# Bidirectional WKV recurrence: exponential factors from one difference by relus on ScalarE, the larger running maximum by TensorE and ScalarE, and the mixing arguments half a slot later

## The diff under test

The forward and backward decay and gain factors now come from one difference d = k - m (m the running maximum before the step) by GpSimd: ScalarE takes gain = exp(-relu(rate - d)) and decay = exp(-relu(d - rate)), so TensorE's `gain_arguments` falls away and ScalarE has two relus more. max(mf, mb) is taken by VectorE for 16 positions only; for the other 512 TensorE forms mb - mf in PSUM, ScalarE takes its relu (`lift`), and TensorE adds mf to it (`peak_sums`). `peaks_2` (the maximum with k + u) moves from the end of VectorE's round into the middle of the next one. GpSimd's mixing arguments move behind `divide`, and the own argument behind `weighted_back`.

```diff
-        rate = sb("rate", [P, 2, SLOTS])
+        rate = sb("rate", [P, 3, SLOTS])
...
+        bent = kvr_w[:].rearrange("p a n -> p (a n)").bitcast(F32)[:, 0:2 * T]
...
+        FEW = T - 512
...
@@ -443,17 +450,22 @@
             def own(j, par):
                 at_least(pool, num_summed, j)
+                pool.wait_ge(own_exp, j + 1)
                 nc.gpsimd.tensor_tensor(own_part, halves(mix[par])[:, 2], slot(v_all, j), ALU.mult).then_inc(own_num, 1)
-            def arguments(j, par):
-                pool.wait_ge(peak_step, j + 1)
+            def lead(j, par):
+                pool.wait_ge(env_ready, j + 1)
                 at_least(pool, sums_a_ready, j - 1)
-                nc.gpsimd.tensor_tensor(halves(decay[par]), excl(env[par]), incl(env[par]), ALU.subtract).then_inc(decay_arg, 1)
+                nc.gpsimd.tensor_tensor(halves(decay[par]), twice(slot(k_all, j)), excl(env[par]), ALU.subtract).then_inc(lead_ready, 1)
+            def mix_arguments(j, par):
                 at_least(pool, num_parts, j - 1)
                 at_least(pool, num_back, j - 1)
                 at_least(pool, den_parts, j - 1)
                 pool.wait_ge(peak_ready, j + 1)
                 nc.gpsimd.tensor_tensor(halves(mix[par])[:, 0:2], excl(env[par]), twice(peak[par]), ALU.subtract).then_inc(mix_arg, 1)
+            def own_argument(j, par):
                 at_least(pool, den_summed, j - 1)
                 at_least(pool, own_num, j - 1)
                 nc.gpsimd.tensor_tensor(halves(mix[par])[:, 2], slot(k_all, j), peak[par], ALU.subtract).then_inc(own_arg, 1)
@@ -470,16 +482,22 @@
             def wkv_round(j, par):
                 if j + 1 < SLOTS:
-                    arguments(j + 1, 1 - par)
+                    lead(j + 1, 1 - par)
                 weighted(j, par)
                 own(j, par)
                 if j:
                     divide(j - 1)
+                if j + 1 < SLOTS:
+                    mix_arguments(j + 1, 1 - par)
                 weighted_back(j, par)
+                if j + 1 < SLOTS:
+                    own_argument(j + 1, 1 - par)
             pool.wait_ge(k_stored, 2 + 2 * B)
             pool.wait_ge(v_stored, 2 + 2 * B)
-            arguments(0, 0)
+            lead(0, 0)
+            mix_arguments(0, 0)
+            own_argument(0, 0)
             wkv_schedule(wkv_round)
             divide(SLOTS - 1)
@@ -601,6 +619,8 @@
             for which, name in enumerate(("decay", "first")):
                 for at, n, tail_ in ((0, B, ""), (B, PAIRS, "_b")):
                     did(V.tensor_scalar(rate[:, which, at:at + n], vec(name + tail_).to_broadcast([P, n]), 1.0 / T, None, ALU.mult))
+            for at, n, tail_ in ((0, B, ""), (B, PAIRS, "_b")):
+                did(V.tensor_scalar(rate[:, 2, at:at + n], vec("decay" + tail_).to_broadcast([P, n]), -1.0 / T, None, ALU.mult))
             did(V.reciprocal(inverses[:, 0:G], aw1c))
             did(V.reciprocal(inverses[:, G:G + 2], col[:, COLS["alpha_w2"]:COLS["alpha_w2"] + 2]))
             settled()
@@ -704,19 +724,20 @@
                 wb = rate_psum[:, j:j + 1].to_broadcast([P, T])
                 at_least(dve, mix_arg, j - 1)
-                at_least(dve, gain_arg, j - 1)
                 V.tensor_tensor_scan(env[par][:, F0:F0 + T], wb, slot(k_all, j), NEG, ALU.add, ALU.max)
                 V.tensor_tensor_scan(env[par][:, B0:B0 + T][:, ::-1], wb, slot(k_all, j)[:, ::-1], NEG, ALU.add, ALU.max).then_inc(env_ready, 1)
             def peaks(j, par):
                 dve.wait_ge(env_ready, j + 1)
-                V.tensor_tensor(peak_psum, env[par][:, 0:T], env[par][:, T + 2:2 * T + 2], ALU.max).then_inc(peak_step, 1)
+                at_least(dve, peak_ready, j)
+                V.tensor_tensor(peak_psum[:, 0:FEW], env[par][:, 0:FEW], env[par][:, T + 2:T + 2 + FEW], ALU.max).then_inc(peak_step, 1)
             def peaks_2(j, par):
                 at_least(dve, own_arg, j - 1)
                 dve.wait_ge(peak_step, j + 1)
+                dve.wait_ge(peak_sum, j + 1)
                 V.scalar_tensor_tensor(peak[par], slot(k_all, j), rate[:, 1, j:j + 1], peak_psum, ALU.add, ALU.max).then_inc(peak_ready, 1)
             def sums_b(j, par):
@@ -763,12 +784,13 @@
                 sums_a_onward(j, par)
                 if j:
                     finish(j - 1, 1 - par)
+                if j + 1 < SLOTS:
+                    peaks_2(j + 1, 1 - par)
                 sums_a_back(j, par)
                 weighted(j, par)
                 if j + 2 < SLOTS:
                     maxima(j + 2, par)
                     peaks(j + 2, par)
-                    peaks_2(j + 2, par)
             def gate_y(s):
@@ -794,10 +816,11 @@
                 hold(dve, x2_ready, s.before + s.nt)
                 statistics(s, 0, stat2_step, stats2_ready, x1)
-            for j in range(2):
-                maxima(j, j)
-                peaks(j, j)
-                peaks_2(j, j)
+            maxima(0, 0)
+            peaks(0, 0)
+            maxima(1, 1)
+            peaks_2(0, 0)
+            peaks(1, 1)
             def start_mlps():
                 dve.wait_ge(y_ready, B + 1)
@@ -1066,19 +1089,33 @@
                 act.wait_ge(den_scaled, j + 1)
                 A.activation(near_one, near_one, ACT.Copy, bias=-2.0).then_inc(minus_two, 1)
+            def lift(j, par):
+                act.wait_ge(peak_gap, j + 1)
+                at_least(act, own_arg, j - 1)
+                A.activation(peak[par][:, FEW:T], peak_psum[:, FEW:T], ACT.Relu).then_inc(peak_lift, 1)
+            def bend_gains(j, par):
+                act.wait_ge(lead_ready, j + 1)
+                at_least(act, gain_exp, j)
+                A.activation(halves(bent), halves(decay[par]), ACT.Relu, bias=rate[:, 0, bass.ds(j, 1)], scale=-1.0).then_inc(gain_bent, 1)
+            def gains(j, par):
+                act.wait_ge(gain_bent, j + 1)
+                at_least(act, y_scaled, j - 1)
+                A.activation(incl(gain[par]), halves(bent), ACT.Exp, scale=-1.0).then_inc(gain_exp, 1)
             def decays(j, par):
-                act.wait_ge(decay_arg, j + 1)
-                A.activation(decay[par], decay[par], ACT.Exp, bias=rate[:, 0, bass.ds(j, 1)]).then_inc(decay_exp, 1)
+                act.wait_ge(gain_bent, j + 1)
+                A.activation(decay[par], decay[par], ACT.Relu, bias=rate[:, 2, bass.ds(j, 1)]).then_inc(decay_bent, 1)
+                act.wait_ge(decay_bent, j + 1)
+                A.activation(decay[par], decay[par], ACT.Exp, scale=-1.0).then_inc(decay_exp, 1)
             def mixes(j, par):
                 act.wait_ge(mix_arg, j + 1)
-                A.activation(mix[par][:, 0:2 * T], mix[par][:, 0:2 * T], ACT.Exp)
+                A.activation(mix[par][:, 0:2 * T], mix[par][:, 0:2 * T], ACT.Exp).then_inc(mix_exp, 1)
                 act.wait_ge(own_arg, j + 1)
-                A.activation(mix[par][:, 2 * T:3 * T], mix[par][:, 2 * T:3 * T], ACT.Exp, bias=rate[:, 1, bass.ds(j, 1)]).then_inc(mix_exp, 1)
-
-            def gains(j, par):
-                act.wait_ge(gain_arg, j + 1)
-                A.activation(incl(gain[par]), incl(gain[par]), ACT.Exp).then_inc(gain_exp, 1)
+                A.activation(mix[par][:, 2 * T:3 * T], mix[par][:, 2 * T:3 * T], ACT.Exp, bias=rate[:, 1, bass.ds(j, 1)]).then_inc(own_exp, 1)
             def invert(j, par):
@@ -1090,23 +1127,27 @@
                 A.activation(inverse, inverse, ACT.Exp, scale=-1.0).then_inc(inverse_ready, 1)
             def wkv_round(j, par):
-                if j + 1 < SLOTS:
-                    decays(j + 1, 1 - par)
                 if j:
                     invert(j - 1, 1 - par)
                 if j + 1 < SLOTS:
-                    mixes(j + 1, 1 - par)
+                    lift(j + 1, 1 - par)
+                    bend_gains(j + 1, 1 - par)
                 if j:
                     correction(j - 1)
                 if j + 1 < SLOTS:
                     gains(j + 1, 1 - par)
+                    decays(j + 1, 1 - par)
+                    mixes(j + 1, 1 - par)
             act.wait_ge(k_stored, 2 + 2 * B)
             act.wait_ge(projected, 1 + B)
             act.wait_ge(mlp_split, 4)
+            act.wait_ge(edges_ready, 15)
             act.preload_act_table_set("natural_log_exp_and_others")
+            lift(0, 0)
+            bend_gains(0, 0)
+            gains(0, 0)
             decays(0, 0)
-            gains(0, 0)
             mixes(0, 0)
             wkv_schedule(wkv_round)
             invert(SLOTS - 1, (SLOTS - 1) % 2)
@@ -1276,18 +1317,16 @@
             projection_schedule(projection_round)
-            def gain_arguments(j, par):
-
+            def peak_sums(j, par):
+                ahead, behind = env[par][:, FEW:T], env[par][:, T + 2 + FEW:2 * T + 2]
+                top = peak_psum[:, FEW:T]
                 pe.wait_ge(env_ready, j + 1)
-                at_least(pe, den_scaled, j - 1)
-                for i, cols in enumerate(PIECES):
-                    if i == 1:
```

(20 more changed lines are left out.)

## The program it belongs to

```
def scan(w, k, v):                      # along T, per channel; a = b = 0, m = -1e38
    mm = max(m + w, k)
    e1 = exp(m + w - mm); e2 = exp(k - mm)      # "decay" and "gain" factors
    a, b, m = e1 * a + e2 * v, e1 * b + e2, mm  # the state BEFORE the step is kept
af, bf, mf = scan forward;  ab, bb, mb = scan backward
kk = k + u
M = max(max(mf, mb), kk)                        # max(mf, mb) is the "larger running maximum"
ef, eb, ec = exp(mf - M), exp(mb - M), exp(kk - M)
y = (ef*af + eb*ab + ec*v) / (ef*bf + eb*bb + ec)
x = x + sigmoid(r) * y @ Wo.T
```

## Baseline

| | before |
|---|---|
| median of 3 runs | 481.52 us (481.35 to 481.89) |
| profiled execution, its own time | 481.29 us |
| span of that execution | 479.5 us |
| TensorE busy | 410.6 us (86%) |
| VectorE busy | 385.2 us (80%) |
| GpSimd busy | 276.8 us (58%) |
| ScalarE busy | 255.3 us (53%) |
| mean granted TensorE clock | 0.941 |

### Its profile

One profiled execution on the slowest core, in us unless ns is written; L12 is line 12 of the kernel. 1 busy time (PEld: TensorE's weight loads), 2 busy tenths in 40 slices (PEclk: granted clock), 3 DMA queues, 4 the chain that ended last, 5 costly groups with the idle time before them and its releaser, 6 DMA issues.

```text
span 479.5 us, 6804 instructions
## 1 busy us (share of the span) xinstructions
PE 410.6 (86%) x2387; PEld 309.3 (64%) x2395; DVE 385.2 (80%) x807; ACT 255.3 (53%) x386; POOL 276.8 (58%) x280
## 2 busy tenths in 40 slices
PE   5899987769788887888856989999999999999954
PEld 5654443547676666666743858787787878695933
DVE  4779995999999999999938567869786979686594
ACT  1248775443534434435233458585857575758643
POOL 2133530899898889889540436464746474646162
PEclk9999999888988898889975999999999999999996
DMA  8800000000000000000032000000101010100011
GB/s 324 246 10 1 1 2 0 0 1 1 0 0 2 0 1 0 0 1 0 1 93 82 0 1 0 13 23 0 34 2 33 2 34 0 35 1 33 2 34 41
DMA packets 10489, 12.66 MB, mean 26 GB/s; under 512 B 600, under 2 KB 9176, under 8 KB 10456
## 3 DMA queue, kind: packets, MB, share of 16 engines
q1 hardware_dynamic: 9592, 9.77, 6.2%
q10 hardware_dynamic: 864, 2.47, 1.3%
HBM read 8.99 MB, written 3.24 MB: 26 GB/s over the span
## 4 chain that ended last, share of the span: by engine, by line
PE 70%; DVE 16%; ACT 7%; issue 4%; DMA 1%; POOL 1%; ACTq 0%; POOLq 0%; DVEq 0%
PE psum L1226 16%; PE psum L1372 14%; PE psum L1297 10%; PE psum L1288 5%; PE psum L1289 5%; PE psum L1413 3%; PE psum L1376 3%; PE psum L1405 2%; PE psum L1220 2%; PE psum L1326 2%; PE psum L1327 2%; PE psum L1404 2%; DVE arena L756 1%; ACT z L1090 1%; ACT z L1088 1%
## 5 line engine op out<-in xcount | busy, mean ns | idle before, releaser
L1372 PE MATMUL psum<-vf_w,arena 128*128 128x192 f32 x396 | 70.7, 328 | 0.5 <-ACT arena L1125 0.3
L1372 PEld LDWEIGHTS psum<-vf_w,arena 128*128 128x128 f32 x396 | 64.0, 190 | 2.1 <-issue 0.7
L1297 PE MATMUL psum<-arena,id 128*128 128x272 f32 (+1 forms) x240 | 59.2, 395 | 7.0 <-POOL arena L464 5.0
L1288 PE MATMUL psum<-k_all,id 128*128 128x272 f32 (+1 forms) x96 | 37.5, 479 | 27.5 <-DVE arena L756 23.7
L1297 PEld LDWEIGHTS psum<-arena,id 128*128 128x128 f32 x240 | 46.4, 194 | 16.1 <-DVE arena L750 7.7
L1120 ACT ACTIVATE arena<-psum,bias 128x512 f32<-128x512 f32 (+1 forms) x54 | 34.9, 651 | 30.9 <-PE psum L1226 30.9
L1288 PEld LDWEIGHTS psum<-k_all,id 128*128 128x128 f32 x96 | 21.8, 237 | 36.0 <-issue 31.6
L1138 ACT ACTIVATE arena<-psum,col,scale 128x512 f32<-128x512 f32 (+1 forms) x54 | 35.2, 746 | 6.7 <-PE psum L1405 6.6
L451 POOL TENSOR_TENSOR arena<-arena 128x1056 f32<-128x1056 f32 x12 | 23.4, 1948 | 24.0 <-DVE psum L714 24.0
L501 POOL TENSOR_SCALAR rs<-mv 128x4 f32<-128x4 f32 (+1 forms) x9 | 2.4, 267 | 58.8 <-DVE mv L833 58.8
L1289 PE MATMUL psum<-arena,z 128*128 128x272 f32 (+1 forms) x96 | 36.3, 467 | 0.0
(11 more groups left out here) (184 smaller groups left out, 1097.0 us busy)
## 6 DMA issues: line engine op xcount, KB each, us to landing
hid<-txt SPq DMA_DIRECT2D x8, 384.0 KB, 3.5
out<-hid SPq DMA_DIRECT2D x8, 384.0 KB
arena<-kf_src ACTq DMA_DIRECT2D x1, 768.0 KB, 6.9
arena<-w SPq DMA_DIRECT2D x1, 768.0 KB, 6.0
arena<-rows SPq DMA_DIRECT2D x1, 672.0 KB, 4.4
arena<-attn_w ACTq DMA_DIRECT2D x1, 576.0 KB, 4.5
vf_w<-vf_src ACTq DMA_DIRECT2D x1, 576.0 KB, 9.3
arena<-tok_w SPq DMA_DIRECT2D x1, 576.0 KB, 11.1
```

The source lines that it names most:

```text
L1288: pe.matmul(gain[par][:, cols], id32[:], slot(k_all, j)[:, at:at + n], start=True, stop=False)
L1297: mm = pe.matmul(gain[par][:, cols], id32[:], part, start=i == 0, stop=i == 2)
L1372: pe.matmul(ps[:, 0:C], kf[:, g, cols], vf_w[:, g], start=g == 0, stop=g == G - 1)
```

## Timing with the edit

Slower: a run takes 2.7% more time than it did.

The changed kernel takes 494.9 us (493.38 to 495.77) against 481.7 us for the kernel before: ratio 1.027, 95% interval 1.024 to 1.030, slower by 13.2 us.

A forecast was written before the change was run, and what follows sets the result against it. A new loop through peaks_2, scan, weighting, sums and peak sums was to bound the slot: 13.1 us plus 0.8 for half clock, about 13.9; 0.8 more in 11 slots, about 9 us, gave 490.5 us, 8 in 10 between 480 and 499.

The forecast's parts named there:

- A new loop through TensorE sets the slot: Recurrence: peaks_2, scan, weighting, sums, two products, relu, two products release the next peaks_2; 13.1 us by sum, about 13.9 predicted.
- The loop is 13.1 us at full clock: Recurrence slot: peaks_2 0.77, scan 1.24, weighting 0.70, sums 5.5, four products 3.6, tails 0.3, relu 0.6, handovers 0.4.
- Half clock adds 0.8 us a slot: TensorE in the recurrence: up to a quarter of the time at half clock, so 0.8 us added, about 13.9 us.
- The slot is 13.1 us before, and so 0.8 us are lost in each: Recurrence: about 13.1 us a slot before against about 13.9 after, 0.8 more in 11 slots, about 9 us.
- The sum held the slots alone: Whole kernel: the predicted added time was only 0.8 us more in each of 11 recurrence slots, about 9 us.
- ScalarE's relus and GpSimd's reordering have slack: Recurrence: ScalarE's extra relus and GpSimd's new order were said to have slack; no time was added for them.
- VectorE gains most of a 0.7 us maximum: VectorE in the recurrence: freed of most of one 0.7 us maximum, it alone would allow about 12 us a slot.

## Afterwards

### Why the kernel got slower, and where the prediction was off

**The main cause.** The change put `peaks_2` (the maximum with k + u) of the next slot ahead of the backward scan and the weighting of this slot in VectorE's list, and made it wait for a maximum that TensorE forms only behind the sums, which wait for that same weighting. The loop (`peaks_2`, scan, weighting, sums, two products, relu, two products) takes 12.85 us at full clock and 14.4 us where TensorE is granted half clock in part of the sums. The slots of the kernel before took 11.95 us with the clock near full and 13.1 us at 0.87 to 0.89. Exchanging that one place, `peaks_2` behind the weighting, with all operations kept, brought the kernel from 494.9 to 480.9 us and the slot to 12.05 us. The slots make up 9.3 us of the 12.1 us that the profiled span grew by, and the start of the recurrence 3.4 us.

- *A new loop through TensorE sets the slot.* Right, and it is the measured chain: with VectorE busy 11.5 us of 12.85, it waits for the last product of the maximum, and TensorE for the weighting.
- *The loop is 13.1 us at full clock.* It measured 12.85: sums 5.61, the four products with their tails 0.86 + 0.87 + 1.13 + 0.87, the relu 0.61, `peaks_2` with scan and weighting 2.7, handovers for the rest.
- *Half clock adds 0.8 us a slot.* It measured 14.42 - 12.85 = 1.57 us in every second slot, so 0.8. With products that only kept TensorE busy, all slots took 12.85 us and the kernel 488.75 us. The Trainium skill, "TensorE: Matmul & The Clock Gate", in "What's actually happening", says that a gate passes a share of the array's clock pulses by how busy TensorE has been recently. The trace agrees: 1.00 with the extra products, 0.88 in every second slot without them.
- *The slot is 13.1 us before, and so 0.8 us are lost in each.* Both sides of this difference were too long, and by luck the errors cancelled: the mean over 11 slots was 12.65 us before, because four slots took 11.4 to 12.4 us, and 13.50 us after. The slot of 13.1 us was the kind with the clock at 0.87 to 0.89, and it was set against a sum at full clock; of the two slots read, one had really ended after 11.94 us. The loss was 0.85 us a slot, 9.3 us in all, where the prediction had 9.
- *The sum held the slots alone.* This is the step that failed: it had no term for the start of the recurrence. There, with no other slot to work on, VectorE stood 3.97 us for the first maximum by way of TensorE and ScalarE, and from the first running maximum to the first backward sums scan it took 17.5 us instead of 14.1. These 3.4 us are most of the distance from the 9 us forecast to the 13.2 us measured; with the whole maximum back on VectorE the start took 15.3 us, and with only `peaks_2` moved behind the weighting 16.8 us.
- *ScalarE's relus and GpSimd's reordering have slack.* Right for the loop of the changed kernel, whose chain holds neither: with both kept and only `peaks_2` moved, the slot takes 12.05 us, ScalarE being busy for 8.4 and GpSimd for 11.6 of it. At 12.05 us the slack is gone, as a relu and GpSimd's operations are then in the chain.
- *VectorE gains most of a 0.7 us maximum.* Too much: the maximum of 16 positions took 0.54 to 0.59 us in most slots, so it gave back less than 0.2 us of 0.72. All twelve together took 10.8 us, where the whole maximum took 10.0 us before.

With the whole maximum back on VectorE, and TensorE's four products and ScalarE's relu for it left out, the kernel still took 492.76 us, which looks like evidence against this. It isn't: TensorE then idled 5.4 us before its sums, was granted 0.75 of its clock, and the sums grew from 5.6 to 8.3 us, in a second loop of similar length (sums, inversion, division, `peaks_2`, scan, weighting; 13.65 us). With products that kept TensorE busy in addition, the same kernel took 479.8 us.

What stays open: why the clock fell in every second slot and not in all, and how much of the 3.4 us at the start is a lower clock there; no run isolated either. By estimate the clock has some 1.6 us of it, since the first two products took 3.57 us in the start and 1.95 us the next time.

### What to carry to other kernels

When work moves to an engine with slack, write down the loop that it joins: which wait releases it, and what in the same round waits for its result. The length of that loop, not any engine's busy share, is the new floor, and an operation's place in an in-order list can be worth more than its duration (one exchange was worth 14 us here, a part of it through TensorE's clock). Sum the first round by itself, where no other slot hides the latency, and check what taking work off TensorE does to its clock before counting the gain.

### What the runs showed of the hardware that was not expected

A VectorE operation on 16 positions can cost as much as one on 528. In the changed kernel this maximum took 0.18 us twice, 0.54 to 0.59 us in eight slots, 2.29 us in the start and 3.70 us once in the slot after it. The timeline of a usual slot:

```profile
184.45 1.12 POOL L471 TENSOR_TENSOR arena<-k_all,arena 128x528 f32<-128x528 f32 x1
185.07 0.54 DVE L734 TENSOR_TENSOR psum<-arena 128x16 f32<-128x16 f32 x1
185.53 1.24 DVE L749 TENSOR_TENSOR_SCAN arena<-arena,psum 128x528 f32<-128x528 f32 x1
```

The GpSimd operation ends at 185.57 and the small maximum at 185.61; in the start the two ends are 93.24 and 93.27. In all ten longer cases the maximum ends 0.03 to 0.05 us after a GpSimd operation. With `peaks_2` behind the weighting, GpSimd's operations fell elsewhere, and the same maximum took 0.18 us in ten of twelve slots. The Trainium skill, "SBUF — State Buffer", in "SBUF: two separate sides", says that a VectorE operation with two inputs in SBUF and a GpSimd operation that reads SBUF exclude each other at a shared port for the length of the whole instruction. These rows agree: the maximum, both of whose inputs lie in SBUF, ends just after GpSimd's operation.

Less work on TensorE made its work longer: with only the sums left to it the granted clock, 0.88 or 1.00 a slot in the changed kernel, was 0.75, and the same 24 passes took 8.3 us instead of 5.6.
